# One-hots of the bucket records' sources: from VectorE's comparison to ScalarE's Abs and Relu

**Trace summary.** The page is one execution under the profiler, slowest core; times in us unless marked ns, Lnnn a source line. Parts: engine busy times, 40 slices in busy tenths (PEclk is TensorE's granted clock), DMA queues, the critical chain, the costliest instruction groups (busy, mean ns, idle before and its releaser), DMA issues. The chain is left out here.

```text
span 2361.6 us, 30686 instructions
## 1 busy us (share of the span) xinstructions
PE 1773.2 (75%) x9180; PEld 1306.9 (55%) x9180; DVE 1568.3 (66%) x3983; ACT 955.5 (40%) x1701; POOL 1374.5 (58%) x1379
## 2 busy tenths in 40 slices
PE   7522668988887876569988888878489887778775
PEld 3312434555555554358766666666267776666554
DVE  7982557998865654232378788876033398888897
ACT  4520134656675764457732222223367621111111
POOL 0587377666666665456656666651556656456640
PEclk9755567999998988779998889989689988788888
DMA  7312122333444444657722222222667512111111
GB/s 237 108 33 69 34 65 77 104 115 113 129 130 126 140 136 128 200 166 234 227 66 67 60 62 64 68 64 90 206 214 233 174 50 52 44 51 45 50 51 35
DMA packets 147506, 254.91 MB, mean 108 GB/s; under 512 B 31416, under 2 KB 82488, under 8 KB 147340
## 3 DMA queue, kind: packets, MB, share of 16 engines
q1 hardware_dynamic: 99692, 161.47, 20.2%
q0 software_dynamic: 43840, 89.72, 15.1%
q10 hardware_dynamic: 3808, 1.71, 0.3%
HBM read 172.66 MB, written 80.11 MB: 107 GB/s over the span
## 5 line engine op out<-in xcount | busy, mean ns | idle before, releaser
L900 POOL DMA_INDIRECT ring<-ytab,idxc x1322 | 1312.3, 993 | 898.8 <-issue 360.4
L1671 DVE TENSOR_SCALAR S<-odd_f,relc,wc 128x129 f32<-128x129 f32 x1370 | 457.9, 402 | 65.1 <-remote 62.3
L1170 PE MATMUL psD<-afull,xs 128*128 128x512 f32 (+1 forms) x1078 | 377.7, 477 | 144.7 <-issue 59.7
L1808 DVE TENSOR_SCALAR okb<-odd_h,reck 128x513 fp32r<-128x513 f16 x450 | 313.4, 742 | 46.4 <-remote 19.1
L1170 PEld LDWEIGHTS psD<-afull,xs 128*128 128x128 f32 (+1 forms) x1078 | 220.5, 213 | 207.2 <-issue 77.2
L1327 ACT ACTIVATE afull<-aring 128x1024 fp32r<-128x1024 f16 (+1 forms) x250 | 245.0, 1032 | 142.2 <-remote 65.6
L1237 PE MATMUL psD<-okb,gs 128*128 128x512 f32 x700 | 222.7, 444 | 73.4 <-issue 44.4
L1082 PE MATMUL psRB<-S,ring 128*128 128x128 f32 (+1 forms) x1368 | 219.0, 309 | 34.8 <-issue 31.7
L1082 PEld LDWEIGHTS psRB<-S,ring 128*128 128x128 f32 (+1 forms) x1368 | 208.2, 222 | 50.0 <-issue 31.6
L1307 ACT ACTIVATE V<-V,val 128x25 f16<-128x25 f16 (+3 forms) x384 | 116.3, 441 | 280.9 <-DVE V L1702 176.3
L1367 ACT ACTIVATE gs<-psT 128x512 fp32r<-128x512 f32 (+1 forms) x148 | 85.4, 581 | 306.7 <-remote 137.2
(11 more groups left out here) (236 smaller groups left out, 2503.1 us busy)
## 6 DMA issues: line engine op xcount, KB each, us to landing
aring<-a_dram SPq DMA_DIRECT2D x120, 512.0 KB
ytab<-yst SPq DMA_DIRECT2D x144, 256.0 KB
a_dram<-aring SPq DMA_DIRECT2D x60, 512.0 KB
ring<-ytab,idxc POOLq DMA_INDIRECT x1322
hrows<-yst SPq DMA_DIRECT2D x96, 64.0 KB
yst<-hrows SPq DMA_DIRECT2D x24, 256.0 KB
yst<-in_x SPq DMA_DIRECT2D x23, 256.0 KB
out<-yst SPq DMA_DIRECT2D x11, 256.0 KB
```

The source lines that it names most:

```text
L900: e.indirect_dma_start(rows_at(n, i, m), None, Y[li % 2], bass.IndirectOffsetOnAxis(ap=idxc[0:m, t:t + 1], axis=0)).then_inc(landed(n), 16)
L1170: last = e.matmul(bank[:], xs[0:m, s, i, :], a, start=(i == 0 and s == 0), stop=(i == NB - 1 and s == 1))
L1671: last = e.tensor_scalar(run3(S[:, n % NS, i, 0:P + 1]), odd128f, relc[:, t:t + 1], wc[:, t:t + 1], ALU.is_equal, ALU.mult)
L1808: last = e.tensor_scalar(run3(okb[:, n % 3 * 2 + j, 0:NR * P + 1]), odd512, reck[:, at:at + 1], None, ALU.is_equal)
```

**Old kernel.**

| | us |
|---|---|
| time, median of 3 runs (lowest to highest) | 2370.41 (2365.91 to 2375.22) |
| the profiled execution's own time | 2363.44 |
| its span | 2361.6 |
| TensorE busy in the span | 1773.2 (75%) |
| VectorE busy | 1568.3 (66%) |
| GpSimd busy | 1374.5 (58%) |
| ScalarE busy | 955.5 (40%) |

**Computes.**

```python
def _rgcn_conv(x, edge_index, edge_type, W, root, bias):
    src, dst = (edge_index[0], edge_index[1])
    x_src = x[src]
    out = x @ root + bias
    for r in range(N_REL):
        mask = (edge_type == r).astype(x.dtype)
        s = jax.ops.segment_sum(x_src * mask[:, None], dst, num_segments=N_NODES)
        c = jax.ops.segment_sum(mask, dst, num_segments=N_NODES)
        mean = s / jnp.maximum(c, 1.0)[:, None]
        out = out + mean @ W[r]
    return out

x = x_init
for l in range(N_LAYERS - 1):
    x = jax.nn.relu(_rgcn_conv(x, edge_index, edge_type, weights[l], roots[l], biases[l]))
x = _rgcn_conv(x, edge_index, edge_type, weights[-1], roots[-1], biases[-1])
out = _layernorm(x_init + x)
```

**Modification.** In layer 3 all groups' one-hots, and in layer 2 those of every other group (the odd ones of a window), are made by ScalarE: two activations Abs(source - partition number), one for each half, with the bias in new columns of `dumpc`, and one in-place Relu(1 - that) over both halves. They are issued behind ScalarE's eviction of `gs`. VectorE keeps the even groups of layer 2. A second semaphore counts ScalarE's groups, a third orders its Abs before its Relu. `pl.shared` is true for layers 1 and 2 and false for layer 3. Items B and D get new figures in the model of costs, from which the fixed order of items is made.

```diff
--- before.py
+++ after.py
@@ -104,6 +104,7 @@
 
         self.second = [[(w not in self.binned[li]) and (self.binned[li].start - w) % 2 == 0 for w in range(self.W[li])]
                        for li in range(NL)]
+        self.shared = [len(b) > 2 for b in self.binned]
         self.span = [4 * (self.win[p[-1]][1] - self.win[p[0]][0]) for p in self.phases]
         self.SCN = max(n * self.parts[p[0]] for n, p in zip(self.span, self.phases))
         assert self.W[0] <= self.D
@@ -122,7 +123,7 @@
         "c_ident": np.eye(P, dtype=np.float32),
         "c_iota": np.tile(e, (P, 1)),
         "c_tri": np.stack([(e[None, :] < e[:, None]), (e[:, None] < e[None, :])], 1).astype(np.float32),
-        "c_col": np.stack([N + e, NR * N + e, e, e + P], 1).astype(np.float32),
+        "c_col": np.stack([N + e, NR * N + e, e, e + P, -e, -(e + P), np.ones(P)], 1).astype(np.float32),
         "c_need": (P * np.array(pl.need, np.float32)).reshape(pl.NP, 2),
         "c_most": pl.most.reshape(pl.NP, 2),
         "c_odd": np.tile(odd_rows(P, np.float32), (P, 1)),
@@ -158,12 +159,9 @@
             return m * 0.44, 0.0, 0.4 * m
         if it[0] == "T":
             return 0.3, 0.0, 0.0
-        if it[0] == "B":
-            m = len(pl.duos[it[2]])
-            return 0.23 * m, 0.47 * m, 0.3 * m
-        if it[0] == "D":
-            m = len(pl.duos[it[2]])
-            return 0.46 * m, 0.47 * m, 0.0
+        if it[0] in "BD":
+            m, half = len(pl.duos[it[2]]), pl.shared[li]
+            return (0.23 if it[0] == "B" else 0.46) * m, (0.45 if half else 0.36) * m, (0.3 if half else 0.44) * m
         return {"N": (0.0, 2.0, 0.0), "M": (0.5, 0.0, 0.6), "F": (0.0, 0.7, 0.0), "G": (0.9, 0.6, 0.0)}[it[0]]
 
     for li in range(NL):
@@ -388,7 +386,9 @@
         ta += 1
         t_uses.append(("s_tA", ta))
     t_of, lasts = {}, []
-    quad_no, duo_no = {}, {}
+    quad_no, duo_no, made = {}, {}, {}
+    nd = na = 0
+    by_dve = lambda li, it: pl.shared[li] and it[2] % 2 == 0
     for li, items in enumerate(layers):
         for n, it in enumerate(items):
             acc_at[li, n] = acc_total
@@ -408,7 +408,9 @@
             elif it[0] == "T":
                 t_of[li, it] = len(t_uses)
                 quad_no[li, it[1], it[2]] = len(quad_no)
-                t_uses.append(("s_ot", len(quad_no)))
+                nd, na = (nd + 1, na) if by_dve(li, it) else (nd, na + 1)
+                made[li, it[1], it[2]] = ("s_ot", nd) if by_dve(li, it) else ("s_oa", na)
+                t_uses.append(made[li, it[1], it[2]])
             elif it[0] == "B":
                 t_of[li, it] = len(t_uses)
                 duo_no[li, it[1], it[2]] = len(duo_no)
@@ -485,7 +487,7 @@
         a_dram = [nc.dram_tensor(f"a_dram{w}", [P, NB * NR * P], F16).ap() for w in range(W)]
 
         ident, iota = sb("ident", [P, P]), sb("iota", [P, P])
-        dumpc = sb("dumpc", [P, 4])
+        dumpc = sb("dumpc", [P, 7])
         ident16 = sb("ident16", [P, P], F16)
 
 
@@ -621,7 +623,7 @@
                  "s_tp s_tev s_fl s_small s_sm s_st s_xt s_pb s_pc s_pv s_pu "
                  "s_ym s_rm s_yev s_rev s_tA s_tV s_S s_pe s_acc s_fin s_sq s_sd s_no s_v2 s_v3 "
                  "s_zero s_rep s_bd s_oh s_dn s_fd s_fp s_bc s_mb s_xa s_cv tSP tPE tACT tDVE tPOOL gd gp s_xw s_n1 "
-                 "s_bt s_ot s_bg s_gv s_ok s_bdn").split()
+                 "s_bt s_ot s_oa s_oz s_bg s_gv s_ok s_bdn").split()
         q = {n: sem(n) for n in names}
         s_ring = [sem(f"s_ring{i}") for i in range(R)]
         s_spare = [sem(f"s_spare{i}") for i in range(SPARE)]
@@ -1213,7 +1215,8 @@
             _, w, k = it
             u, n = t_of[li, it], quad_no[li, w, k // 2]
             t_free(e, u)
-            e.wait_ge(q["s_ot"], n + 1)
+            s, count = made[li, w, k // 2]
+            e.wait_ge(q[s], count)
             for j, b in enumerate(pl.duos[k]):
                 o = (b % 4) * P
                 blocks = [i for i in (2 * b, 2 * b + 1) if i < NB]
@@ -1256,6 +1259,12 @@
         layouts = [(pl.span[i], pl.parts[p[0]]) for i, p in enumerate(pl.phases)]
         fresh = [i for i in range(2, len(layouts)) if layouts[i] != layouts[i - 1]]
 
+        def slot_free(e, n):
+
+            if n > 1:
+                last = [v for (l, w, k), v in duo_no.items() if quad_no[l, w, k // 2] == n - 2][-1]
+                e.wait_ge(q["s_bg"], last + 1)
+
         def scalar_engine(e):
             e.dma_start(ident[:], c_ident).then_inc(q["s_c"], 16)
             e.dma_start(xn[:, 0:nxt0, :], x[0:nxt0 * P, :].rearrange("(k p) f -> p k f", p=P)).then_inc(q["s_x0"], 16)
@@ -1307,8 +1316,20 @@
                     last = e.activation(pbc(v, n)[:, n:2 * n, i], pbe(v, n)[:, :, i], ACT.Copy, scale=val1[:, t:t + 1])
                 last.then_inc(q["s_pv"], 1)
 
+            def apart(li, it):
+
+                n, m = quad_no[li, it[1], it[2]], len(pl.quads[it[2]])
+                e.wait_ge(q["s_bt"], n + 1)
+                slot_free(e, n)
+                for b in range(2):
+                    last = e.activation(oT[:, n % 2, b, 0:m * P], tbank(t_of[li, it])[:, 0:m * P], ACT.Abs, bias=dumpc[:, 4 + b:5 + b])
+                last.then_inc(q["s_oz"], 1)
+                e.wait_ge(q["s_oz"], made[li, it[1], it[2]][1])
+                e.activation(oT[:, n % 2, 0:2, 0:m * P], oT[:, n % 2, 0:2, 0:m * P], ACT.Relu, bias=dumpc[:, 6:7], scale=-1.0
+                             ).then_inc(q["s_oa"], 1)
+
             values(0)
-            lb = 0
+            lb, spread = 0, None
             for li, items in enumerate(layers):
                 order = [it for it in items if it[0] == "C"]
                 turned = set()
@@ -1365,6 +1386,17 @@
                         if n > 1:
                             e.wait_ge(q["s_bdn"], n - 1)
                         e.activation(gs[:, n % 2, 0:2 * D * m], tbank(t_of[li, it])[:, 0:2 * D * m], ACT.Copy).then_inc(q["s_gv"], 1)
+                        if spread:
+                            if not by_dve(*spread):
+                                apart(*spread)
+                            spread = None
+                    elif it[0] == "T":
+                        spread = li, it
+                    elif it[0] == "F" and it[1] + 1 == DN and it[1] + 1 < pl.W[li]:
+                        if not by_dve(*spread):
+                            e.wait_ge(q["s_dn"], piece_no[li, ("C", it[1], NPC - 1)] + 1)
+                            apart(*spread)
+                        spread = None
                     elif it[0] == "C" and it[1] not in pl.built[li]:
                         n = it[1] * NPC + it[2]
                         for ahead in order[n:n + TAHEAD + 1]:
@@ -1788,9 +1820,7 @@
 
                 n, m = quad_no[li, it[1], it[2]], len(pl.quads[it[2]])
                 e.wait_ge(q["s_bt"], n + 1)
-                if n > 1:
-                    last = [v for (l, w, k), v in duo_no.items() if quad_no[l, w, k // 2] == n - 2][-1]
-                    e.wait_ge(q["s_bg"], last + 1)
+                slot_free(e, n)
                 for b in range(2):
                     last = e.tensor_scalar(oT[:, n % 2, b, 0:m * P], tbank(t_of[li, it])[:, 0:m * P], dumpc[:, 2 + b:3 + b], None,
                                            ALU.is_equal)
@@ -1855,7 +1885,8 @@
                         e.wait_ge(q["s_mb"], f + 1)
                         e.tensor_tensor(ms, banks_of(li, w)[:], ms, ALU.mult).then_inc(q["s_fd"], 1)
                         if w + 1 == DN and w + 1 < pl.W[li]:
-                            compare(*spread)
+                            if by_dve(*spread):
+                                compare(*spread)
                             spread = None
                             keys(duo_no[li, DN, 0])
                     elif it[0] == "T":
```

**Outcome.** New time over old: 0.984, so faster.

The kernel after takes 2325.52 us (median of 10 runs, 2311.45 to 2341.43), the kernel before beside it 2365.25 us: ratio 0.984, 95% interval 0.981 to 0.987, that is 40 us faster. The profiled execution spans 2328.6 us (before 2361.6).

A forecast was written before the change was run, and what follows sets the result against it. VectorE was taken to bound layer 3, VectorE and TensorE layer 2; relieved, TensorE would bind at 86% busy. 43 us plus 14 us, less a fifth of the 57, left 46 us: predicted 2324 us, range 2282 to 2366.

The forecast's parts named there:

- a fifth (11 us): Both layers: a fifth off the 57 us, since one-hots take 0.8 us longer between evictions of `gs` that TensorE's sums await.
- VectorE's busy share as the bound: Layer 3's bucket windows: VectorE, 86% busy, holds them; once relieved, TensorE's 350 us become the bound, at 86% 407 us.
- foretold 96: Layer 3's bucket windows: moving the one-hots of all 70 groups takes 96 us of work off VectorE.
- foretold 291 us of VectorE: Layer 3's bucket windows: VectorE's work falls from 387 to about 291 us of 450.
- foretold 46 us: Whole kernel: the gain left of 57 us from layers 2 and 3 after a fifth is taken off.
- Layer 3's term: Layer 3's bucket windows: 407 us instead of 450 with TensorE at 86%, a gain of 43 us.
- Layer 2's term: Layer 2's bucket windows: 24 groups moved, 36 us off VectorE; TensorE's 335 us at 86% make 389 instead of 403: 14 us.
- ScalarE's cost: Each moved full group: two evictions of 512 columns (0.58 us each) and one pass over 1024 (1.03 us), 2.2 us.
- foretold 154: Layer 3's bucket windows: added ScalarE work, from 2.2 us a group for the 70 moved groups.
- foretold 53%: Layer 3's bucket windows: ScalarE's busy share rises from 19% to about 53%, so it has room.
- The prediction's rival: Most of 94 moved groups: late `gs` evictions hold TensorE 1 us longer, half regained, about 2410 us; slower had 0.12.

**Why the prediction was right, and which of its steps were not.**

The predicted 2324 us met the measured 2325.5, and that is luck in good part. The sum was 43 us from layer 3 and 14 from layer 2, less a fifth (11 us) for later evictions of `gs`. Layer 3 gave 38 us, by another way than foretold, and layer 2 gave none; the 11 us taken off happened to stand in for most of the 14 that did not come.

**The main cause.** Making the one-hots on ScalarE and a new order of the items together brought the 40 us, and neither did it alone. With the engines of after and the order of before (the move) the kernel took 2353.2 us, with the order of after and the engines of before (the order) 2354.2, beside 2362.2 for the kernel before on the same chip: 9 and 8 us. On another chip, side by side, the move with the old order took 2373.6 us, the whole change 2355.6 and the kernel before 2393.0: 19 and 37 us (the order alone was not run there). The order comes from the change's new cost figures, which leave 16 of layer 3's 100 groups of gathered rows to the time behind the last window. In the ten bucket windows of layer 3 this is what the traces give (us; the tail is from the last window's end to the kernel's):

| | windows | tail | sum |
|---|---|---|---|
| before | 458 | 25 | 484 |
| move only | 448 | 26 | 474 |
| order only | 404 | 66 | 470 |
| both | 380 | 66 | 446 |

A group taken out of the windows shortens them by (458 - 404)/16 = 3.4 us with VectorE full and by (448 - 380)/16 = 4.3 us with VectorE relieved, and lengthens the tail by (66 - 25)/16 = 2.6 us. That the number of groups counts was tried by itself: with the engines and the cost figures of after, but all 100 groups back ahead of the last window's end, the kernel was 21 us slower than the kernel after on the same chip (2376.4 against 2355.6) and so as slow as the move with the old order (2373.6).

**Where TensorE's time went.** Groups of TensorE's matmuls in layer 3's windows (busy us, mean ns of one, idle time before them), first of the kernel before: two lines of the sums (item D), two of the picks (item B), two of the gathered rows, two of the spread that waits for a free bank and so for the one-hots (item T).

```profile
L1237 PE MATMUL psD<-okb,gs 128*128 128x512 f32 x300 | 96.4, 449 | 33.2 <-issue 27.0 <-ACT gs L1367 6.0
L1237 PE MATMUL psB<-okb,gs 128*128 128x512 f32 x200 | 62.9, 442 | 9.4 <-issue 6.3 <-ACT gs L1367 3.0
L1222 PE MATMUL psT<-xs,oT 128*128 128x256 f32 (+1 forms) x316 | 61.9, 319 | 13.8 <-DVE oT L1795 9.6 <-issue 4.0
L1082 PE MATMUL psRB<-S,ring 128*128 128x128 f32 (+1 forms) x316 | 54.4, 328 | 0.0
L1082 PE MATMUL psGR<-S,ring 128*128 128x128 f32 x256 | 37.8, 296 | 0.0
L1222 PE MATMUL psY<-xs,oT 128*128 128x256 f32 (+1 forms) x174 | 35.6, 332 | 6.3 <-DVE oT L1795 4.5 <-issue 1.8
L1207 PE MATMUL psT<-ident,recr 128*128 128x128 f16 x162 | 18.2, 236 | 28.4 <-DVE oT L1795 22.9 <-issue 5.5
L1207 PE MATMUL psY<-ident,recr 128*128 128x128 f16 x80 | 9.7, 245 | 7.3 <-issue 2.7 <-DVE oT L1795 2.6 <-DVEq L1785 2.0
```

The lines of the sums and of the spread with the move alone:

```profile
L1243 PE MATMUL psD<-okb,gs 128*128 128x512 f32 x299 | 93.8, 440 | 39.3 <-ACT gs L1391 19.7 <-issue 19.6
L1243 PE MATMUL psB<-okb,gs 128*128 128x512 f32 x200 | 62.1, 435 | 20.6 <-ACT gs L1391 11.7 <-issue 8.9
...
L1212 PE MATMUL psT<-ident,recr 128*128 128x128 f16 x162 | 17.3, 227 | 13.7 <-issue 7.9 <-ACT oT L1331 5.8
L1212 PE MATMUL psY<-ident,recr 128*128 128x128 f16 x80 | 9.9, 250 | 3.0 <-ACT oT L1331 1.6 <-issue 1.5
```

The same with the order alone:

```profile
L1235 PE MATMUL psD<-okb,gs 128*128 128x512 f32 x300 | 89.6, 422 | 13.0 <-ACT gs L1365 7.5 <-DVE okb L1806 3.6 <-issue 1.9
...
L1235 PE MATMUL psB<-okb,gs 128*128 128x512 f32 x200 | 62.0, 436 | 3.1 <-ACT gs L1365 1.8 <-issue 1.1 <-DVE okb L1806 0.2
...
L1205 PE MATMUL psT<-ident,recr 128*128 128x128 f16 x150 | 16.3, 230 | 29.8 <-DVE oT L1793 27.1 <-issue 2.6
L1205 PE MATMUL psY<-ident,recr 128*128 128x128 f16 x92 | 10.1, 229 | 17.3 <-DVE oT L1793 11.4 <-issue 3.5 <-DVEq L1783 2.4
```

And with both, the kernel after:

```profile
L1240 PE MATMUL psD<-okb,gs 128*128 128x512 f32 x300 | 90.6, 425 | 10.0 <-issue 6.2 <-ACT gs L1388 2.5 <-DVE okb L1838 1.3
L1225 PE MATMUL psT<-xs,oT 128*128 128x256 f32 (+1 forms) x332 | 61.8, 308 | 16.0 <-issue 6.3 <-ACT oT L1328 6.2 <-ACT V L1361 3.5
L1240 PE MATMUL psB<-okb,gs 128*128 128x512 f32 x200 | 61.1, 430 | 10.2 <-issue 10.2
L1084 PE MATMUL psGR<-S,ring 128*128 128x128 f32 x240 | 35.0, 292 | 0.0
L1084 PE MATMUL psRB<-S,ring 128*128 128x128 f32 x208 | 31.5, 301 | 0.0
L1225 PE MATMUL psY<-xs,oT 128*128 128x256 f32 x158 | 30.6, 318 | 4.8 <-ACT oT L1328 4.8
L1209 PE MATMUL psT<-ident,recr 128*128 128x128 f16 x150 | 16.4, 230 | 12.8 <-ACT oT L1328 10.3 <-issue 2.5
L1209 PE MATMUL psY<-ident,recr 128*128 128x128 f16 x92 | 9.7, 224 | 7.6 <-ACT oT L1328 6.6 <-issue 1.0
```

TensorE waits in three places, and two of them change. Ahead of the spread it stands 36 us before, 17 with the move, 47 with the order, 20 with both: the move to ScalarE takes this wait away. Ahead of the sums it stands 43 us before, 60 with the move, 16 with the order, 20 with both: the new order takes that one away. Ahead of the picks it stands 20 to 23 us in all four. Either half alone makes the other wait longer, and only both halves shorten both. The ends of TensorE's records are modelled, so a single gap is rough, and some of what is shown ahead of the sums may be the picks' own time: of the picks in the windows before whose record can be matched to the signal of their end, 13 of 85 signalled over 1 us after the record ended (14 of 81 with the move, 4 of 101 with the order, 11 of 95 with both). But the pattern came again on the second chip: ahead of the spread 16 us with the move and 18 with both, ahead of the sums 56 and 25.

From before to after TensorE's idle time in the windows falls by 38 us (458 - 354 = 104 against 379 - 314 = 65) and its busy time by 41, of which 26 are the gathered rows' matmuls (92 against 66). Most of the rest is the same matmuls taking less time, at a mean granted clock of 0.91 instead of 0.87. The clock has two levels here, 1.2 and 2.4 GHz. By the trace's clock records it stood at the lower one for 123 us of these windows before and for 67 after; it fell mostly where TensorE had just stood more than it worked, and rose where it had worked nearly without a pause. The Trainium skill says the same in "TensorE: Matmul & The Clock Gate", Part 1, that the array is throttled by default and activity releases it.

**The step that failed: VectorE's busy share as the bound.** The prediction held that VectorE, 86% busy, holds layer 3, and that without the one-hots TensorE becomes the bound and reaches those 86%. The move alone took 81 us of work off VectorE in the windows (399 to 318; foretold 96), and they got 11 us shorter; TensorE's share of them went from 77% only to 76% (342 of 447 us). It reached 83% only with the new order (314 of 379). The foretold 291 us of VectorE came true, as 290, only because the 16 groups that left the windows took another 28 us of it along (399 to 371 with the order alone). The share of busy time of VectorE was read as a bound, while the fixed order around it left TensorE waiting in two places. The trace of before showed them: the prediction named one wait of 7.2 us ahead of the sums, and in the windows there were 36 us ahead of the spread and 43 ahead of the sums.

**The order was taken as given.** The diff changes cost figures from which the order is made, and no term of the prediction's sum was for that. It was worth -54 us in the windows and +41 in the tail with the engines of before. With the old order the foretold 46 us were 9 on one chip and 19 on another.

**Layer 3's term, 43 us,** was measured as 38 (484 against 446), as the difference of 79 us in the windows and 41 in the tail.

**Layer 2's term was 0.** The prediction gave layer 2, where VectorE and TensorE were equally busy, 14 us by the same rule. With layer 2 put back on VectorE the kernel took 2327.8 us, with all its groups on ScalarE 2323.8 (0.985 and 0.984 of the kernel before on that chip, the whole change 0.984), and VectorE's busy time in its windows of 358, 326 and 290 us left them at 432, 426 and 426. That VectorE was as busy as TensorE (both about 82%) did not make it a bound.

**ScalarE's cost** for a full group, two Abs and a Relu one after the other, was put at 2.2 us and measured 2.52: the Abs takes 0.687 us where the copy of the same shape takes 0.595, and the Relu 1.15 where a copy of 1024 columns takes 1.05. (The prediction's 0.58 and 1.03 are means over mixed shapes.) "ScalarE: Activation LUTs" of the Trainium skill, What ACT_TABLE_LOAD costs, gives about 93 ns for each operand that is a pointer to one value per partition; the bias of the Abs is one, and the 92 ns between 0.687 and 0.595 agree. The load came out as foretold: ScalarE's busy time in the windows grew by 146 us with the move alone (88 to 233; foretold 154), to 52% of them (foretold 53%). After, it is 61%, because the windows are shorter (232 of 379 us). Room was left.

**The other side.** The prediction's rival was that TensorE stands a microsecond longer in most moved groups, because each eviction of `gs` behind a one-hot comes late; the 11 us taken off were for the same. The loss did not come: the kernel got faster. But the waits ahead of the sums did grow, from 43 to 60 us, when only the engine changed, while those ahead of the spread fell by 19. With the Relu left out of that kernel the spread's wait fell further, to 3 us, the sums' grew to 73, and the windows stayed at 447 us, so the longer one-hot is not shown to hold them. The whole time without the Relu, though, was 36 us below the kernel before on its chip (2354.6 against 2390.9), where the move with it gained 9 and 19 on two others; that a shorter one-hot would gain something in the old order is therefore not excluded.

Why the old order makes TensorE wait ahead of the sums even when VectorE is only 71% busy stays open, and so does why a gathered group costs the windows 3.4 to 4.3 us when its matmuls take 1.2 (66.5 us for 56 groups).

**What to carry to other kernels.**

Before forecasting from an engine's busy share, look at what the order of the work makes the bound engine wait for, each wait by itself: here TensorE stood in two different places, and a change that removes one wait alone gives little. If the diff touches figures from which a schedule is made, lay the two orders side by side first and count what moved; work that leaves a crowded stretch for an idle tail can be worth as much as the change itself, less what the tail then costs. A busy share of 82% on two engines in one stretch does not say that relieving one of them helps.

**What the runs showed of the hardware.**

The same program differed by more between chips (before: 2362, 2391 and 2393 us) than by either half of the change, so times can be compared on one chip only. No table was loaded for Abs and Relu: the profile after shows two loads of 1.283 us, as the one before. With a bias of one value per partition both functions cost ScalarE 0.09 to 0.10 us more than a plain copy of as many columns (0.687 against 0.595 us for 512 columns out of PSUM; 1.150 against 1.049 for 1024 out of SBUF, where the copy read 16-bit values).
